# One cross-attention stage in an encoder layer: grouping of the products with V, another fold of the partial sums, preparation moved into the lead-in, and paired scores in the last chunk

## The diff under test

- Product with V: in quads 0, 1, 2 and 5 of a chunk both sides are issued together after the fourth step; in quads 3, 4, 6 and 7 side 0 follows the second step and side 1 the fourth, as before. In the last chunk all quads are as before.
- `sums` transposes the four 128-column blocks of `accS` instead of multiplying with `fold`, in step 12 instead of 8; VectorE adds the four strips out of PSUM with a strided reduction into `osum` and divides from there. ScalarE's copy of the product stands in step 5 instead of 4.
- Eight items (`xT(1)`, `qT(1,0)`, `qT(0,1)`, `qT(1,1)` and `qs` 2 to 5) move from the chunks into the lead-in, among its last maxima. The 14 that are left stand three to a chunk, in steps 8, 15 and 22 of chunks 0 to 4; from chunk 8 on `qs` stands in step 14.
- The last chunk's scores are issued two at a time, even steps from partitions 0 to 63 and odd ones from 64 to 127. For that the transposed maxima also come out in rows 96 and 97, `kparts` has ones there too, and ScalarE copies these rows for chunk 15.

```diff
@@ -47,16 +47,17 @@
 
 
 LEAD = NBLK + 1
+SUMS_AT = 12
 NPAIR_K = S // 1024
 PRO = [("xT", 0), ("kv", 0, 0), ("qT", 0, 0), ("ks", 0, 0), ("ks", 0, 1), ("qs", 0), ("max", 0, 0, 0), ("max", 0, 1, 0),
        ("ks", 0, 2), ("ks", 0, 3), ("max", 0, 2, 0), ("max", 0, 3, 0), ("max", 0, 0, 1), ("kv", 0, 1), ("max", 0, 1, 1),
        ("max", 0, 2, 1), ("ks", 0, 4), ("ks", 0, 5), ("max", 0, 3, 1), ("max", 0, 0, 2), ("ks", 0, 6), ("ks", 0, 7),
-       ("max", 0, 1, 2), ("max", 0, 2, 2), ("v", 0, 0), ("max", 0, 3, 2), ("max", 0, 0, 3), ("qs", 1), ("max", 0, 1, 3),
-       ("max", 0, 2, 3), ("v", 0, 1), ("max", 0, 3, 3), ("max", 1, 0, 0), ("max", 1, 0, 1), ("max", 1, 0, 2),
-       ("max", 1, 0, 3), ("rows", 0)]
-LATER = [("qs", 2), ("qT", 1, 0), ("xT", 1), ("qT", 0, 1), ("qs", 3), ("kv", 1, 0), ("v", 1, 0), ("ks", 1, 0),
-         ("qs", 4), ("ks", 1, 1), ("ks", 1, 2), ("ks", 1, 3), ("qs", 5), ("kv", 1, 1), ("ks", 1, 4), ("ks", 1, 5),
-         ("qs", 6), ("ks", 1, 6), ("ks", 1, 7), ("v", 1, 1), ("qs", 7), ("qT", 1, 1)]
+       ("max", 0, 1, 2), ("qs", 1), ("max", 0, 2, 2), ("v", 0, 0), ("max", 0, 3, 2), ("qT", 1, 0), ("max", 0, 0, 3),
+       ("v", 0, 1), ("max", 0, 1, 3), ("qs", 2), ("max", 0, 2, 3), ("xT", 1), ("max", 0, 3, 3), ("qT", 0, 1),
+       ("max", 1, 0, 0), ("qs", 3), ("max", 1, 0, 1), ("qs", 4), ("max", 1, 0, 2), ("qT", 1, 1), ("max", 1, 0, 3),
+       ("qs", 5), ("rows", 0)]
+LATER = [("kv", 1, 0), ("qs", 6), ("v", 1, 0), ("ks", 1, 0), ("ks", 1, 1), ("ks", 1, 2), ("ks", 1, 3), ("kv", 1, 1),
+         ("qs", 7), ("ks", 1, 4), ("ks", 1, 5), ("ks", 1, 6), ("ks", 1, 7), ("v", 1, 1)]
 NCHUNK = B * NCH
 
 
@@ -64,15 +65,18 @@
 
     at = {}
     for n, what in enumerate(LATER):
-        at.setdefault((n // 4, 4 + 7 * (n % 4)), []).append(what)
+        at.setdefault((n // 3, 8 + 7 * (n % 3)), []).append(what)
     for c in range(8, NCHUNK):
-        at.setdefault((c - 2, 4), []).append(("qs", c))
+        at.setdefault((c - 2, 14), []).append(("qs", c))
     for g in range(1, NCHUNK):
         at.setdefault((g - 1, 30), []).append(("rows", g))
     return at
 
 
 BETWEEN = placed()
+
+AT_ONCE, APART = {3: (0, 1)}, {1: (0,), 3: (1,)}
+SIDES_AT = [AT_ONCE, AT_ONCE, AT_ONCE, APART, APART, AT_ONCE, APART, APART]
 AHEAD_OF = [(c, blk, kp) for c in range(1, NCHUNK) for blk in range(NBLK) for kp in range(NPAIR_K)][NPAIR_K:]
 
 
@@ -90,7 +94,7 @@
         ring[what] = len(ring)
     for g in range(NCHUNK):
         for s in range(KT):
-            if s == 8 and g:
+            if s == SUMS_AT and g:
                 max_turn["sums", g - 1] = len(max_turn)
             for what in BETWEEN.get((g, s), ()):
                 exp_turn[what] = len(exp_turn)
@@ -197,13 +201,13 @@
             pickK = [xb(f"pickK{i}", [P, 4, P], F32R) for i in range(2)]
             pickQ = [xb(f"pickQ{i}", [P, 8, P], F32R) for i in range(2)]
             ones_at = xb("ones_at", [P, 1])
-            fold = xb("fold", [P, VW])
+            osum = xb("osum", [P, NBLK, XD + 1])
             kparts = [xb(f"kparts{b}", [P, S], F32R) for b in range(B)]
             qparts = xb("qparts", [P, B * XH * L], F32R)
             V = [xb(f"V{b}", [P, KT, VW]) for b in range(B)]
             mxp = xb("mxp", [P, 2 * NBLK, NPAIR_K])
             mneg = xb("mneg", [P, 2, NBLK])
-            mparts = [xb(f"mparts{i}", [P, NBLK, 66], F32R) for i in range(2)]
+            mparts = [xb(f"mparts{i}", [P, NBLK, 98], F32R) for i in range(2)]
             accS = xb("accS", [P, 512])
             oden = xb("oden", [P, NBLK])
         kTb = [sb(f"kTb{i}", [P, B * L]) for i in range(2)]
@@ -363,12 +367,13 @@
                 nc.gpsimd.memset(qz[i][:], 0.0).then_inc(qz_done, 1)
 
             for c in range(NCHUNK):
-                hi, lo = mparts[c % 2][:, :, 32], mparts[c % 2][:, :, 33]
+                hi, lo = mparts[c % 2][:, :, 32:98:64], mparts[c % 2][:, :, 33:98:64]
+                least = mneg[:, c % 2, :].unsqueeze(2).broadcast_to([P, NBLK, 2])
                 pool.wait_ge(mneg_ready, c + 1)
                 if c >= 2:
                     pool.wait_ge(exp_filled, EXP_TURN["rows", c - 2] + 1)
-                ch.step(CP(hi, mneg[:, c % 2]))
-                TT(lo, mneg[:, c % 2], hi.bitcast(F32), ALU.subtract).then_inc(mparts_ready, 1)
+                ch.step(CP(hi, least))
+                TT(lo, least, hi.bitcast(F32), ALU.subtract).then_inc(mparts_ready, 1)
 
 
             def low_x(n):
@@ -527,7 +532,7 @@
                 dst = exp_bank(("rows", c))
                 pe.wait_ge(mparts_ready, c + 1)
                 for i in range(NBLK):
-                    last = mm(dst[0:66, i * P:(i + 1) * P], mparts[c % 2][:, i, :], identr[:], start=True, stop=True)
+                    last = mm(dst[0:98, i * P:(i + 1) * P], mparts[c % 2][:, i, :], identr[:], start=True, stop=True)
                 last.then_inc(exp_filled, 1)
 
             turn_of = {"xT": x_T, "qT": q_T, "kv": kv_proj, "ks": k_rows, "v": v_rows_of, "qs": q_rows,
@@ -546,8 +551,8 @@
                 if i:
                     last.then_inc(max_filled, 1)
 
-            def scores(g, s, dst):
-                mm(dst[:], kparts[g // NCH][FOR_EXP, s * P:(s + 1) * P], qparts[FOR_EXP, g * CW:(g + 1) * CW],
+            def scores(g, s, dst, rows):
+                mm(dst[:], kparts[g // NCH][rows, s * P:(s + 1) * P], qparts[rows, g * CW:(g + 1) * CW],
                    start=True, stop=True).then_inc(exp_filled, 1)
 
             def weighted(g, v, side):
@@ -566,8 +571,7 @@
             def sums(g, dst):
                 pe.wait_ge(acc_saved, g + 1)
                 for i in range(NBLK):
-                    last = mm(dst[:, i * VW:(i + 1) * VW], accS[:, i * P:(i + 1) * P], fold[:],
-                              start=True, stop=True)
+                    last = tr(dst[:, i * P:(i + 1) * P], accS[:, i * P:(i + 1) * P], ident[:])
                 return last
 
             def close_T(b):
@@ -613,16 +617,23 @@
                     if s == 0:
                         have(("rows", g))
                     have(("ks", g // NCH, s // 4))
-                    dst, ahead = exp_bank(("s", g, s)), pair_at(g, s)
-                    if ahead and s % 2 == 0:
-                        pair = max_ready(*ahead)
-                    scores(g, s, dst)
-                    if ahead:
-                        max_half(*ahead, s % 2, pair, FOR_MAX)
-                    if s % 2 and s >= 4:
-                        weighted(g, s // 4 - 1, s % 4 // 2)
-                    elif s % 2 and g:
-                        weighted(g - 1, QUADS - 1, s % 4 // 2)
+                    ahead = pair_at(g, s)
+                    if g == NCHUNK - 1 and s % 2 == 0:
+                        here, there = exp_bank(("s", g, s)), exp_bank(("s", g, s + 1))
+                        scores(g, s, here, FOR_EXP)
+                        scores(g, s + 1, there, FOR_MAX)
+                    elif g < NCHUNK - 1:
+                        dst = exp_bank(("s", g, s))
+                        if ahead and s % 2 == 0:
+                            pair = max_ready(*ahead)
+                        scores(g, s, dst, FOR_EXP)
+                        if ahead:
+                            max_half(*ahead, s % 2, pair, FOR_MAX)
+                    for side in (APART if g == NCHUNK - 1 else SIDES_AT[s // 4]).get(s % 4, ()):
+                        if s >= 4:
+                            weighted(g, s // 4 - 1, side)
+                        elif g:
+                            weighted(g - 1, QUADS - 1, side)
             G = NCHUNK
             for side in range(2):
                 weighted(G - 1, QUADS - 1, side)
@@ -920,6 +931,8 @@
 
             def max_move(c):
                 src = filled(("rows", c))
+                if c == NCHUNK - 1:
+                    A(qparts[96:98, c * CW:(c + 1) * CW], src[96:98, :], ACT.Copy)
                 A(qparts[32:34, c * CW:(c + 1) * CW], src[32:34, :], ACT.Copy).then_inc(exp_free, 1)
 
             move_of = {"xT": x_move, "qT": q_high, "kv": kv_high, "ks": k_move_rows, "v": v_move_rows,
@@ -938,7 +951,7 @@
                 for s in range(KT):
                     for what in BETWEEN.get((g, s), ()):
                         move_of[what[0]](*what[1:])
-                    if s == 4 and g:
+                    if s == 5 and g:
                         sums_move(g - 1)
                     if s == 18 and g == NCHUNK - 1:
                         close_move(0)
@@ -1173,11 +1186,12 @@
 
             def sums_rows(g, src, done):
                 b, c = g // NCH, g % NCH
-                rows = src.rearrange("p (i c) -> p i c", i=NBLK)
-                ch.step(nc.vector.reciprocal(oden[:], rows[:, :, XD]))
+                quarters = src.rearrange("p (i k c) -> p i c k", i=NBLK, k=4)
+                ch.step(nc.vector.reduce_sum(osum[:], quarters[:, :, 0:XD + 1, :], AX))
+                ch.step(nc.vector.reciprocal(oden[:], osum[:, :, XD]))
                 den = oden[:].rearrange("p (h t o) -> p h t o", t=2, o=1)
```

(13 more changed lines are left out.)

## The program it belongs to

```python
qh = (layernorm(x) @ w_q).reshape(B, 256, 16, 16)        # 16 heads of width 16
kvp = concatenate([ctx, ctx], axis=1) @ w_kv             # one K and one V for all heads
k, v = kvp[..., :16], kvp[..., 16:]
p = softmax(einsum('bhid,bjd->bhij', qh, k) / 4, axis=-1)
x = x + einsum('bhij,bjd->bhid', p, v).reshape(B, 256, 256) @ w_concat
```

## Baseline

| what | value |
|---|---|
| median of three runs | 662.59 us |
| the profiled execution, whole | 660.11 us |
| its span, first to last instruction | 658.3 us |
| mean granted TensorE clock | 0.98 of full |
| busy: TensorE matmul, VectorE, ScalarE, GpSimd | 92%, 79%, 64%, 13% |
| lead-in, until the maxima of chunk 0 are in place | 0 to 43.5 us |
| chunks 0 to 15 | 43.5 to 426 us |
| self attention and experts | 426 to 658 us |

### One profiled run, no edit

The page is one execution under the profiler, slowest core; times in us unless marked ns, Lnnn a source line. Parts: engine busy times, 40 slices in busy tenths (PEclk is TensorE's granted clock), DMA queues, the critical chain, the costliest instruction groups (busy, mean ns, idle before and its releaser), DMA issues.

```text
span 658.3 us, 12319 instructions
## 1 busy us (share of the span) xinstructions
PE 605.2 (92%) x4592; PEld 331.2 (50%) x4592; DVE 522.1 (79%) x821; ACT 422.0 (64%) x838; POOL 85.3 (13%) x117
## 2 busy tenths in 40 slices
PE   3779999999999999999999999988999997888996
PEld 1344334434434434434443434454777775767885
DVE  6787687878888898889889991247888887689996
ACT  1337778878878888888888888624545452434442
POOL 5000000000000000000000000001211110257774
PEclk9969999999999999999999999989999999998998
DMA  8630000000000000000000000001011100222231
GB/s 312 259 120 1 1 1 1 1 2 1 1 1 1 1 2 1 1 1 2 1 2 1 2 1 1 1 0 49 13 53 33 32 8 9 56 74 80 79 89 40
DMA packets 11092, 21.97 MB, mean 33 GB/s; under 512 B 1826, under 2 KB 6692, under 8 KB 10020
## 3 DMA queue, kind: packets, MB, share of 16 engines
q1 hardware_dynamic: 11044, 21.31, 9.8%
HBM read 20.78 MB, written 0.52 MB: 32 GB/s over the span
## 4 chain that ended last, share of the span: by engine, by line
PE 82%; DVE 10%; ACT 3%; issue 3%; DMA 2%; POOL 0%; SPq 0%; DVEq 0%; ACTq 0%
PE bank L550 24%; PE bank L561 22%; PE pairS L824 5%; PE pairS L660 5%; DVE mxp L1163 4%; PE bank L841 4%; PE pairS L691 4%; PE pairS L569 2%; PE bank L702 2%; PE bank L725 2%; PE bank L717 2%; ACT accS L932 1%; PE bank L493 1%; DMA ctx<-ctxT 1%; PE bank L521 1%
## 5 line engine op out<-in xcount | busy, mean ns | idle before, releaser
L1163 DVE TENSOR_REDUCE mxp<-pairS 128x1 f32<-128x1024 f32 x256 | 310.9, 1223 | 52.0 <-PE pairS L544 50.7
L948 ACT ACTIVATE Pb<-bank 128x512 f32<-128x512 f32 x512 | 279.2, 596 | 56.0 <-PE bank L550 35.7
L550 PE MATMUL bank<-qparts,kparts 64*128 64x512 f32 x512 | 192.0, 450 | 5.3 <-DVE kvl L1158 2.1
L544 PE MATMUL pairS<-kparts,qparts 64*128 64x512 f32 x512 | 188.3, 458 | 5.7 <-DVE mxp L1163 4.6
L561 PE MATMUL bank<-Pb,V 128*32 128x256 f32 x2048 | 163.4, 391 | 7.6 <-ACT accS L932 7.2
L550 PEld LDWEIGHTS bank<-qparts,kparts 64*128 64x128 f32 x512 | 77.7, 186 | 101.1 <-ACT Pb L948 44.0
L561 PEld LDWEIGHTS bank<-Pb,V 128*32 128x32 f32 x2048 | 40.4, 108 | 100.0 <-issue 54.3
L544 PEld LDWEIGHTS pairS<-kparts,qparts 64*128 64x128 f32 x512 | 75.8, 187 | 11.7 <-DVE mxp L1163 6.5
L980 ACT ACTIVATE Pb<-pairS,snb 128x256 f32<-128x256 f32 x64 | 29.7, 469 | 52.2 <-DVE snb L1246 49.0
L370 POOL CAST mparts<-mneg 128x4 fp32r<-128x4 f32 x16 | 3.0, 190 | 379.5 <-DVE mneg L1171 379.5
L691 PE MATMUL pairS<-kTb,qz 128*128 128x256 f32 x128 | 32.8, 380 | 0.0
(11 more groups left out here) (170 smaller groups left out, 778.7 us busy)
## 6 DMA issues: line engine op xcount, KB each, us to landing
ctx<-ctxT SPq DMA_DIRECT2D x4, 2048.0 KB, 8.1
wU<-w_up SPq DMA_DIRECT2D x18, 256.0 KB, 2.7
wA<-w_qkv SPq DMA_DIRECT2D x8, 384.0 KB, 3.3
wD<-w_down SPq DMA_DIRECT2D x18, 128.0 KB, 2.3
wO<-w_out SPq DMA_DIRECT2D x8, 128.0 KB, 2.1
xs<-x SPq DMA_DIRECT2D x2, 256.0 KB, 5.9
out<-xs SPq DMA_DIRECT2D x2, 256.0 KB, 2.2
wq<-w_q SPq DMA_DIRECT2D x1, 256.0 KB, 4.3
```

Source lines behind the costliest of these rows:

```text
L544: last = mm(dst[:, i * 512:(i + 1) * 512], qparts[rows, at:at + P], kparts[c // NCH][rows, k:k + 512], start=True, stop=True)
L550: mm(dst[:], kparts[g // NCH][FOR_EXP, s * P:(s + 1) * P], qparts[FOR_EXP, g * CW:(g + 1) * CW], start=True, stop=True).then_inc(exp_fille ...
L948: A(PT[:, s % 8, :], src, ACT.Exp, scale=1.0 / np.sqrt(XD)).then_inc(exp_free, 1)
L1163: nc.vector.reduce_max(mxp[:, c % 2 * NBLK + blk, kp:kp + 1], pairS[n % 2][:], AX).then_inc(max_free, 1)
```

## Measured

The kernel now needs 1.5% less time.

The changed kernel took 649.85, 652.67, 655.84 and 656.27 us, median 654.25, against 663.12 for the kernel before in four runs. The ratio is 0.9847 with a 95% interval of 0.9809 to 0.9885: faster by 1.5%, some 10 us (8.9 between the two medians), where 15.2 us were forecast. The median lies inside the stated range (640.0 to 655.5), but near its upper end, and outside the 643 to 652 that the prediction gave its own forecast. A second set of six runs gave 0.9853 (0.981 to 0.9897).

What follows compares the result with a forecast made beforehand. TensorE's order was taken to set the chunk, VectorE hardly faster. Terms -3.0 - 0.3 - 13.6 + 2.0 - 0.3 = -15.2 us took 662.6 to 647.4 us; own range 643 to 652, stated range 640 to 655.5.

Steps and rivals of the forecast that it cites:

- rival (b): TensorE's clock still falls to half in the lead-in, some +6 us, and chunk 0 starts cold: 654.5 us; chance 0.13.
- The moved items: Chunks 0 to 5: with eight items gone, 142.1 us in sum against 155.7, so -13.6.
- The lead-in: Before chunk 0: the items added among the last maxima cost +2.0 us, between 1.2 and 3.5.
- The steady chunk: Chunks 6 to 13: 22.0 us each against 22.37, together -3.0 us.
- Whole quad: 1.22 + 0.33 + 1.00 = 2.55: Quad with both sides issued together: fourth score waits for the first exp, so 2.55 us, 0.09 more than halved.
- VectorE keeps up: In whole quads: VectorE needs 2.46 us for a quad's two maxima, so it does not hold TensorE back.
- a wait that the forecast let go entirely: First product's 0.51 us wait for ScalarE's copy `accS`, claimed to go in chunks 1 to 14.
- The 0.5 for the transposed maxima: Part of the steady chunk's sum: 0.5 us left for the transposed maxima and rounding.
- The fold: `sums` as four transposes: 0.59 us to the next score against 1.01, -0.42 per chunk, with about 0.2 of waiting in step 12.
- The last chunk: Chunk 15: paired scores held by the bank ring, extras stay, `accS` wait costs about 1.1 us; in all -0.3 us.
- (a): Whole quads: the fourth score does not wait, a quad takes 2.46 us, -6 us, so 641.4; chance 0.12.
- (c): Whole quads: fourth score waits for the second exp, 0.49 us more each, 59 quads, +29, so 676; chance 0.05.

Runs made afterwards that it cites:

- the items alone: Kernel before with only the moved items and their new steps: 646.96 us, ratio 0.975; run again on another chip, 653.26 us, ratio 0.9799.
- the change again: The changed kernel run once more with no edit, against the kernel before: 655.0 us, ratio 0.9853.
- the old steps: Kernel before with eight items moved into the lead-in, but the items that stay and `qs` in their former steps: 652.85 us, ratio 0.9815.
- one whole quad: Kernel before with the moved items, `sums` as transposes in step 12, and only quad 2 whole in chunks 1 to 14: 647.31 us, ratio 0.9731.

## Review

### Why the prediction was right, and where it was wrong

The mechanism was right in its main term, and several smaller terms were mis-sized. The number is partly luck. The forecast for the median was 647.4 and 654.25 came, 6.9 us more: 4.9 of that are in the profiled execution (649.85 against 644.9; 4.7 of them in its span, taken term by term below), and the rest is that the median now lies 4.4 us above the profiled execution and not 2.5, which no experiment explains. The value is near rival (b)'s 654, but not by rival (b)'s cause, and it is inside the range only because the range was stretched for the rivals.

**The moved items** were the main term and right. -13.6 was forecast for chunks 0 to 5 and -13.2 measured, and the run with the items alone shows the cause: its chunks 0 to 5 take 141.2 us against 142.5, and it is not slower than the whole change. What the forecast did not see is that some 1 us of this, by the estimate above, is the clock: the items filled TensorE's waits at the end of the lead-in, and chunk 0 began at full clock and not at half.

**The lead-in** was forecast at +2.0 and came as +3.76. Counted from the first maxima, which no edit touches, to the copy of the maxima of chunk 0, five profiles at full clock there (the change again, both runs of the items alone, the old steps, one whole quad) give 26.36 to 26.39 us, against 23.90 before. So the eight items cost 2.5, near the 2.0 taken and inside the stated 1.2 to 3.5. The other 1.3 of the first profile are 0.2 of a later start and 1.1 of the `kv` item at half clock, and no part of the change.

**The steady chunk** was forecast at 22.0 and is 22.21. Two terms were mis-sized. "Whole quad: 1.22 + 0.33 + 1.00 = 2.55": it is 1.18 + 0.44 + 1.00 = 2.62, because the product stands 0.44 behind a score that comes alone and not 0.33 as behind the second of two (242.24 after 241.80 in the timeline above). In quad 5 the same 2.6 comes from VectorE's bank ahead of the third score, which the forecast had taken to be free ("VectorE keeps up"), and in quad 1 the product waits for `accS`, a wait that the forecast let go entirely. The four whole quads last 2.61, 2.67, 2.62 and 2.62, 0.32 more than 4 x 2.55. Quad 3 with `sums` and `qs` came out 0.1 better than forecast (3.81 us), which leaves 0.22. The 0.5 for the transposed maxima held, but the "98 columns instead of 66 in `rows`" used up the 0.10 in it that was rounding; over 15 chunks these are 1.5 us, and not "below 0.5 in sum".

**The fold** stood in the sum as 0.59 + 0.2 in place of 1.01. The wait behind it was named; with a whole quad ahead the two came to 0.68 and not 0.79. What the forecast did not see is that the old `sums` already stood at the edge of that same wait, so that in the old order its -0.42 was worth 0.08. For the final number this did not matter.

**The last chunk** was forecast at -0.3 and is +0.71. The pairs behave as forecast (1.15 and 1.28 in turn, 1.215 in the mean), and so does the wait for `accS` (1.23 against 1.1). Two things failed. The sum was off before anything ran: its own terms, -0.3 for the pairs, -0.3 for each of two slacks and +1.1 for `accS`, make +0.2, or -0.2 with the 0.42 of the transposes. And the copy of rows 96 and 97, "0.59 once", was put at "below 0.5 in sum" and left out: it stands ahead of exp 30 of chunk 14, which is 0.59 later by it, and the first pair of scores waits 0.77 us for that exp. No run took this copy away alone, but the others leave room for it: 26.24 with the items alone, -0.41 for the transposes, +0.77 for the copy to `accS` in step 5 (26.96 against 26.19), -0.18 for the pairs (26.96 against 27.14) make 26.42, and 26.96 was measured. The paired scores need that copy and are worth 0.2 us, so the pairing as a whole cost some 0.4 (an estimate).

**The rivals.** (a), a fourth score without a wait, is refuted: 1.18 us from the first to the fourth. The gapless first quad that spoke for it ran at half clock, its four scores 1.45 us apart (44.38 to 45.83 in the kernel before), and so could not show the wait; at full clock, with the items alone, they are 1.16 apart (46.86 to 48.02). (c), the whole quads costing 0.49 more each, is refuted, though its direction is not: with all quads whole a chunk grows by 0.40. (b), the clock, happened in part. TensorE did not fall to half clock in the last items of the lead-in in the profile after, nor in nine others of the twelve profiles with moved items. In two it did: with all quads whole the clock was 0.50 from 30 us to the end of the lead-in, and from the first maxima to the copy of the maxima of chunk 0 it took 37.9 us and not 26.4; in the kernel with the last chunk's scores one at a time it was 0.50 from 32 to 40 us, and it took 30.8. So (b)'s +6 was too low for the worst case. Spells between 28 and 60 us appear in seven of the twelve, mostly in 48 to 58 us; such a spell costs 3.0 us in chunk 0 (26.43 against 23.40). It is one part of the spread between runs and not the larger: what follows the chunks varies from 230.3 to 236.0 us over all the profiles. The Trainium skill, "TensorE: Matmul & The Clock Gate", The HAM clock gate, says that how many matmuls run at half clock at a kernel's start varies from run to run; here the same program also shows a spell in its middle in one run and none in the other. The Trainium skill's rule in the same section, that activity brings the full clock back, does not agree with the profile with all quads whole: from 30 to 46 us TensorE's row was busy all the time, and the granted clock stayed at 0.50.

### What to carry to other kernels

Where one engine sets the pace of a stage, moving work out of that stage was worth 13 us there, at a price of 2.5 in the stage that took it, and reordering inside it 1.5 (one whole quad) to 3.2 (the new steps of the items). Two short rings tied three engines together here, so that a cheaper instruction on the pacing engine ended in a wait for a bank: before pricing such a saving, add up the loop through the ring (0.46 to the reduction's start, 1.23 of it, 0.14 to the release) and see how near the old order already stood. Undo each part of a compound change by itself: here one part carried all of the gain, and of the others one was worth keeping, at a single place.

### What the runs showed of the hardware that had not been expected

- One program, the items alone, began its first maxima at 19.71 us in one run and at 21.34 in the other, and started chunk 0 1.66 us apart by it, at full clock in both.
- A score that comes alone, and not as the second of two in a row, has 0.43 to 0.44 us to the matmul behind it, against 0.33: 0.44 behind a wait (241.80 to 242.24 in the changed kernel), 0.43 behind a projection with no wait (53.33 to 53.76 in the kernel before).
- A spell at half clock, once begun, lasted through windows in which TensorE's row was busy all the time (4.00 of 4 us in 52 to 56 us of the second run of the items alone).
- A strided VectorE reduction of 272 fp32 elements out of PSUM took 0.44 us, against 0.68 for 512 elements in a row: 0.08 more than in proportion to their number (0.36), so the stride of 32 cost at most that.
